# A four-layer graph network: 1563 columns of edges in place of 1568, and 13 columns per softmax layer fetched row by row by SyncE

**Profile.** The page is one execution under the profiler, slowest core; times in us unless marked ns, Lnnn a source line. Parts: engine busy times, 40 slices in busy tenths (PEclk is TensorE's granted clock), DMA queues, the critical chain, the costliest instruction groups (busy, mean ns, idle before and its releaser), DMA issues. The chain is left out here.

```text
span 13405.4 us, 94250 instructions
## 1 busy us (share of the span) xinstructions
PE 5140.7 (38%) x26901; PEld 3464.6 (26%) x26901; DVE 5114.0 (38%) x16881; ACT 2301.6 (17%) x6620; POOL 9729.5 (73%) x10218
## 2 busy tenths in 40 slices
PE   7766662466665000000044544655646511000002
PEld 5555552244443000000022323333323310000002
DVE  9866763466665232332301010010000052445543
ACT  1433331244442000000011111111111100000000
POOL 1777777777777777777677777777777767777775
PEclk6877776677876555555555555555555555555555
DMA  1222222122211122222111111111111151222222
GB/s 39 64 51 56 51 56 80 44 58 58 58 55 43 44 53 54 56 57 51 36 32 33 28 34 27 28 34 28 29 33 28 23 172 28 72 74 75 63 75 66
DMA packets 900941, 685.61 MB, mean 51 GB/s; under 512 B 672652, under 2 KB 830476, under 8 KB 889676
## 3 DMA queue, kind: packets, MB, share of 16 engines
q1 hardware_dynamic: 570780, 487.64, 12.0%
q0 software_dynamic: 326560, 191.43, 8.8%
q10 hardware_dynamic: 3088, 0.51, 0.0%
HBM read 373.74 MB, written 305.14 MB: 51 GB/s over the span
## 5 line engine op out<-in xcount | busy, mean ns | idle before, releaser
L600 POOL DMA_INDIRECT rec<-slot,place x1568 | 1510.9, 964 | 491.1 <-issue 473.5
L1385 POOL DMA_INDIRECT flow<-message,turn x1568 | 1502.7, 958 | 500.5 <-issue 478.1
L1054 POOL DMA_INDIRECT l1got<-table,far x1568 | 1498.2, 956 | 500.9 <-issue 500.9
L964 POOL DMA_INDIRECT got<-table,far x1568 | 1488.5, 949 | 496.2 <-issue 477.6
L1054 POOL DMA_INDIRECT l3got<-table,far x1568 | 1481.0, 945 | 499.9 <-issue 499.9
L1377 POOL DMA_INDIRECT comb<-table,far x1568 | 1480.6, 944 | 477.9 <-issue 477.9
L1150 PE MATMUL banks<-fix_diag,ones 128*128 128x512 f32 x4 | 4.2, 1142 | 4263.4 <-DVE fix_diag L1174 4263.4
L1410 DVE COPY message<-far 128x56 int32<-128x56 int32 x28 | 7.1, 255 | 3129.3 <-DMA flow<-message,turn 3129.2
L1456 PE MATMUL banks<-ident,comb 128*80 128x128 f32 x1568 | 404.1, 416 | 1840.7 <-DMA comb<-table,far 1840.7
L1150 PEld LDWEIGHTS banks<-fix_diag,ones 128*128 128x128 f32 x4 | 1.0, 310 | 4264.7 <-DVE fix_diag L1174 4264.7
L1456 PEld LDWEIGHTS banks<-ident,comb 128*80 128x80 f32 x1568 | 296.5, 207 | 1897.1 <-issue 1863.6
(11 more groups left out here) (319 smaller groups left out, 13296.9 us busy)
## 6 DMA issues: line engine op xcount, KB each, us to landing
sums<-l3out SPq DMA_DIRECT2D x28, 3808.0 KB, 11.4
rank0row<-lows SPq DMA_DIRECT2D x56, 896.0 KB
rank1row<-lows SPq DMA_DIRECT2D x56, 896.0 KB
sums<-l1out SPq DMA_DIRECT2D x28, 1120.0 KB, 4.5
spread<-zeros SPq DMA_DIRECT2D x126, 224.0 KB
came<-flow SPq DMA_DIRECT2D x14, 1904.0 KB, 12.0
rec<-slot,place POOLq DMA_INDIRECT x1568
got<-table,far POOLq DMA_INDIRECT x1568
```

Of the source, the lines that this page charges most:

```text
L600: pool.indirect_dma_start(rec, bass.IndirectOffsetOnAxis(ap=place[u][:, j:j + 1], axis=0), slots[u][:, j, :], None).then_inc(s_put[u], 16)
L964: pool.indirect_dma_start(got[i % 3][:, j, :], None, table0, bass.IndirectOffsetOnAxis(ap=far[0][:, i * CW + j:i * CW + j + 1], axis=0))\
L1054: pool.indirect_dma_start(self.gots[i % 2][:, j, :], None, self.table, bass.IndirectOffsetOnAxis(ap=far[self.k][:, i * CW + j:i * CW + j + ...
L1385: pool.indirect_dma_start(flow, bass.IndirectOffsetOnAxis(ap=turn[:, at:at + 1], axis=0), message[(i - 1) % 2][:, j, :], None).then_inc(s_ ...
```

**Timings so far.**

| | us |
|---|---|
| median of 3 runs | 13396.0 |
| lowest, highest | 13378.67, 13407.12 |
| the profiled execution | 13407.23 |
| its span | 13405.4 |
| GpSimd busy | 9729.5 (73% of the span) |
| TensorE matmuls busy | 5140.7 (38%) |
| VectorE busy | 5114.0 (38%) |
| ScalarE busy | 2301.6 (17%) |

**Task.**

```python
h = relu(layernorm(x))
# L0: mean of neighbours
summed = segment_sum(h[src], dst);  x += relu(concat(h, summed / max(cnt, 1)) @ W + b)
# L1: attention, 4 heads of 8
scores = einsum('ehd,ehd->eh', q[dst], k[src]) / sqrt(8)
e = exp(scores - segment_max(scores, dst)[dst])
x += h + (segment_sum(e * v[src], dst) / segment_sum(e, dst)) @ Wo
# L2: two edge MLPs, summed by dst and by src
fwd_agg = segment_sum(mlp(concat(h[dst], h[src], attr)), dst)
bwd_agg = segment_sum(mlp(concat(h[src], h[dst], attr)), src)
x += mlp(concat(fwd_agg, bwd_agg))
# L3: attention over src, 4 heads of 32, score from two scalars per node
e = leaky_relu(a_src[src] + a_dst[dst], 0.2);  att = segment_softmax(e, src)
x += mean_heads(segment_sum(att * hp[dst], src)) + bias
```

**Patch.**

`NC` becomes 1563 = ceil(200000 / 128); tiles and the sorting stages keep `NT` = 1568 columns. Pieces have the widths 56 x 26, 40, 36, 31 in place of 56 x 28, and all waits and slices go by them. In the scatter of layer 2, GpSimd waits for messages by groups of 4 columns. In the softmax passes the scanned near rows go into PSUM, not back in place. In 13 pieces per softmax pass (i = 1, 3, ..., 25) the last column is left out of GpSimd's gathers; SyncE fetches its 128 rows with 128 DMAs of one row each, the row numbers loaded from SBUF into registers eight at a time, from a tile that a transpose on TensorE fills at the start of the pass.

```diff
-NC = 1568
+NC = -(-E // P)
+NT = 1568
 CW = 56
-PC = NC // CW
+WIDTHS = [CW] * 26 + [40, 36, 31]
+PC = len(WIDTHS)
...
+        LINES = 26
 class SoftPass:
-                self.weight = [psum[2 + u][:, 0:CW * HEADS]... for u in range(2)]
-                self.mask, self.reset = psum[4][:, 0:CW], psum[5][:, 0:CW]
+                self.weight = [psum[u][:, CW * HEADS:2 * CW * HEADS]... for u in range(2)]
+                self.mask, self.reset = psum[2][:, 0:CW], psum[2][:, CW:2 * CW]
+                self.near = banks[:, 4:8, :].rearrange("p b w -> p (b w)")[:, 0:CW * NW].rearrange("p (c w) -> p c w", w=NW)
+                self.s_rows = [sem(f"{name}_rows{u}") for u in range(2)]
+                self.columns, self.lined = sb(name + "_columns", [P, LINES], F32, c), sb(name + "_lined", [LINES, P], I32, c)
...
+            def by_rows(self, i):
+                return i % 2 == 1 and i < LINES
+
+            def sp_rows(self, sp, i, some_rows):
+                u = i % 2
+                for first in some_rows:
+                    _, names = nc.values_load_multi_w_load_instructions(self.lined[i:i + 1, first:first + 8], engines=[mybir.EngineType.SP])
+                    for p, name in zip(range(first, first + 8), names):
+                        sp.dma_start(self.gots[u][p:p + 1, CW - 1, :], self.table[bass.ds(name, 1), :]).then_inc(self.s_rows[i // 2 % 2], 16)
+
+            def sp_near(self, sp, i):
+                if i >= 2:
+                    sp.wait_ge(self.s_scored, i - 1)
+                sp.dma_start(self.nears[i % 2][:, 0:WIDTHS[i], :], by_edge(self.spread_d, i)).then_inc(self.s_near[i % 2], 16)
+
+            def sp_store(self, sp, i):
+                sp.wait_ge(self.s_sums, i + 1)
+                sp.dma_start(by_edge(self.sums, i), self.outs[i % 2][:, 0:WIDTHS[i], :]).then_inc(self.s_kept[i % 2], 16)
+
             def sp(self, sp):
                 sp.wait_ge(self.s_spread, NB * 16)
...
+                self.sp_near(sp, 0)
+                self.sp_near(sp, 1)
+                sp.wait_ge(self.s_lined, 2)
+                for i in range(PC):
+                    rows = self.by_rows(i)
+                    if rows:
                         if i >= 2:
+                            sp.wait_ge(self.s_used, i - 1)
+                        self.sp_rows(sp, i, range(0, 32, 8))
+                    if 2 <= i + 1 < PC:
+                        self.sp_near(sp, i + 1)
+                    if rows:
+                        self.sp_rows(sp, i, range(32, 64, 8))
+                    if i:
+                        self.sp_store(sp, i - 1)
+                    if rows:
+                        self.sp_rows(sp, i, range(64, P, 8))
...
             def pool(self, pool):
-                    for j in range(CW):
+                    for j in range(WIDTHS[i] - 1 if self.by_rows(i) else WIDTHS[i]):
...
             def dve(self, dve, score, value):
-                        ins = dve.tensor_tensor_scan(nr[:, :, f], mask, nr[:, :, f], 0.0, ALU.mult, ALU.add)
+                        ins = dve.tensor_tensor_scan(nr[:, :, f], mask, loaded[:, :, f], 0.0, ALU.mult, ALU.add)
...
-                    dve.wait_ge(self.s_got[u], (i // 2 + 1) * (16 * CW))
-                    score(dve, link, nr, got, self.score).then_inc(self.s_scored, 1)
+                    dve.wait_ge(self.s_got[u], landed(i, 2) - 16 * sum(self.by_rows(j) for j in range(u, i + 1, 2)))
+                    if self.by_rows(i):
+                        dve.wait_ge(self.s_rows[i // 2 % 2], (i // 4 + 1) * (16 * P))
+                    score(dve, link, nr, got, loaded, to).then_inc(self.s_scored, 1)
...
-            def score1(dve, link, nr, got, to):
-                link(dve.tensor_tensor(nr[:, :, :], nr[:, :, :], got[:, :, 0:D], ALU.mult))
+            def score1(dve, link, nr, got, product, to):
+                link(dve.tensor_tensor(product, nr, got[:, :, 0:D], ALU.mult))
...
 # layer 2, GpSimd
-                            pool.wait_ge(s_out2, i * PG)
                             pool.wait_ge(s_ids, i)
-                            for j in range(CW):
-                                at = (i - 1) * CW + j
+                            for j in range(WIDTHS[i - 1]):
+                                at = piece(i - 1).start + j
+                                if j % GC == 0:
+                                    pool.wait_ge(s_out2, group(i - 1) + j // GC + 1)
```

More of the change, by code:

```diff
@@ L27 @@
 HG = 8
-GR = NC // GC
+GR = NT // GC
 SC = 28
-SL = NC // SC
+SL = NT // SC
 SG = SC // GC
@@ L116, in gnn_kernel @@
         Hs = sb("Hs", [P, NBP, D], F32)
[L117 to L120, removed]
+        near = [sb(f"near{k}", [P, NT], I32) for k in range(2)]
+        far = [sb(f"far{k}", [P, NT], I32) for k in range(2)]
+        keep = [sb(f"keep{k}", [P, NT], BF16) for k in range(2)]
+        turn = sb("turn", [P, NT], I32)
         iof = sb("iof", [P, P], F32)
@@ L193, in width @@
             def width(self, n):
-                return min(P, NC - n * P)
+                return min(P, NT - n * P)
             def pe(self, pe):
@@ L231, in node_tables @@
             link(dve.scalar_tensor_tensor(last[:, :], seed[k][:, :], -1.0, count[k][:, :], ALU.add, ALU.add))
-            link(dve.tensor_scalar(lasti[k][:, :], last[:, :], 0.0, None, ALU.max))
+            link(dve.tensor_scalar(lasti[k][:, :], last[:, :], 0.0, float(ER - 1), ALU.max, ALU.min))
             link(dve.tensor_scalar(first[:, :], seed[k][:, :], dump[:, 0:1], None, ALU.subtract))
@@ L434, in gnn_kernel @@
         with Scope() as c:
-            idso = [sb(f"idso{k}", [P, NC], I32, c) for k in range(2)]
-            low = [sb(f"low{k}", [P, NC], BF16, c) for k in range(2)]
-            high = [sb(f"high{k}", [P, NC], BF16, c) for k in range(2)]
+            idso = [sb(f"idso{k}", [P, NT], I32, c) for k in range(2)]
+            low = [sb(f"low{k}", [P, NT], BF16, c) for k in range(2)]
+            high = [sb(f"high{k}", [P, NT], BF16, c) for k in range(2)]
             hots0 = Hots("rank0", c, low[0], high[0], 4, GC, bank_steps(0))
@@ L552, in gnn_kernel, with columns, put_total @@
             ea_r = edge_attr.bitcast(I32)[EFULL * NC:E, :].unsqueeze(0)
-            ZP = NC // 14
+            ZP = -(-NC // 14)
+            def columns(s):
+                return min(SC, NC - s * SC)
+            def put_total(s):
+                return sum(16 * columns(i) for i in range(s % RECS, s + 1, RECS))
             with nc.Block() as block:
@@ L562, in _ @@
                         if s >= RECS:
[L563 to L566, removed]
+                            sp.wait_ge(s_put[u], put_total(s - RECS))
+                        at, m = slice(s * SC, s * SC + columns(s)), columns(s)
+                        sp.dma_start(slots[u][0:EVEN, 0:m, 2:RW], ea_v[0:EVEN, at, :]).then_inc(s_attr[u], 16)
+                        sp.dma_start(slots[u][EVEN:EFULL, 0:m, 2:RW], ea_v[EVEN:EFULL, at, :]).then_inc(s_attr[u], 16)
                         n = min(SC, max(EPART - s * SC, 0))
@@ L598, in _ @@
                             pool.wait_ge(rank0.pos, g + 1)
-                            for j in range(g % SG * GC, (g % SG + 1) * GC):
+                            for j in range(g % SG * GC, min((g % SG + 1) * GC, columns(s))):
                                 pool.indirect_dma_start(rec, bass.IndirectOffsetOnAxis(ap=place[u][:, j:j + 1], axis=0),
@@ L683, in dve_second @@
                 k, e = self.k, self.edge
-                link(dve.tensor_scalar(self.same[:, :], near[k][:, :], e[:, 0:1], None, ALU.is_equal))
+                link(dve.tensor_scalar(self.same[:, :], near[k][:, 0:NC], e[:, 0:1], None, ALU.is_equal))
                 link(dve.tensor_reduce(self.length[:, :], self.same[:, :], X, ALU.add))
@@ L696, in piece, with landed, in_slot @@
         def piece(i):
-            return slice(i * CW, (i + 1) * CW)
+            return slice(sum(WIDTHS[:i]), sum(WIDTHS[:i + 1]))
+        def landed(i, ring):
+            return sum(16 * WIDTHS[j] for j in range(i % ring, i + 1, ring))
+        def in_slot(u, ring):
+            return len(range(u, PC, ring))
         def by_edge(t, i):
@@ L915, in gnn_kernel @@
             carry = tail[:, 0:D]
[L916 to L920, removed]
+            low = sb("low_b", [P, NT], BF16, c)
+            high = sb("high_b", [P, NT], BF16, c)
+            low32 = sb("low32_b", [P, NT], I32, c)
+            high32 = sb("high32_b", [P, NT], I32, c)
+            lowf = sb("lowf_b", [P, NT], F32, c)
             hots = Hots("rank1", c, low, high, 4, GC, bank_steps(1))
@@ L941, in _ @@
                             sp.wait_ge(s_taken, i - 2)
-                        sp.dma_start(back[i % 3][:, :, :], rec.rearrange("(p c) w -> p c w", c=NC)[:, piece(i), :]).then_inc(s_back[i % 3], 16)
+                        sp.dma_start(back[i % 3][:, 0:WIDTHS[i], :], rec.rearrange("(p c) w -> p c w", c=NC)[:, piece(i), :]).then_inc(s_back[i % 3], 16)
                     turned1.sp(sp)
@@ L962, in _ @@
```

(107 more changed lines are left out.)

136 lines of the change are left out of this document (72 added, 64 removed).

**Estimate beforehand.** GpSimd's back-to-back issue of one indirect DMA per column was taken to bound every edge pass. The terms summed to 13396 - 71 - 45 - 40 = 13240 us, range 13180 to 13350 us.

**Outcome.** Run time went down by 1.2%.

The changed kernel takes 13236.07 us (median of 4 runs, 13234.52 to 13236.82); the kernel before, with one more run, 13399.31 us. The ratio is 0.988, 95% interval 0.9863 to 0.9898: 163 us less. The profiled executions have spans of 13235.0 and 13405.4 us.

The account below looks back on a forecast made before the run.

Parts of the forecast that it names:

- Columns: GpSimd's edge passes: 5 columns fewer in six passes and 13 in two, 56 x 1.27 = 71 us.
- The PSUM operand: First softmax pass: product reads one operand from PSUM, ending a GpSimd issue delay of about 1.75 us; 28 pieces, about 45 us.
- Ends of passes: Shorter last pieces, 56 to 31 columns, and group waits: some 18 and 8 us in softmax passes, 15 elsewhere; about 40 us.
- SyncE's rows: Softmax passes: 128 row fetches per taken column at 0.6 to 1.0 us each, 77 to 128 us, fit beside loads and stores.
- The rival: Softmax passes: rows cost 1.3 us or more, GpSimd waits for buffers, about 13600 us; chance of over 0.2% slower 0.17.

**Why the prediction was right in its total, and wrong in one term.**

**The main cause.** Every edge pass is a chain of GpSimd issues of 1.249 us per column (1.263 us where it scatters), and the change takes issues, delays between them and waits out of that chain. The kernel went from 13399 to 13236 us, 163 us. The largest part is 56 gathers fewer, 70 us. The parts, each put back alone:

| part | us | from |
|---|---|---|
| 5 columns fewer in 6 passes | 37.5 | 30 x 1.249 |
| 26 columns fetched by SyncE | 32.5 | 26 x 1.249 |
| the delay at every second piece, smaller with 55 gathers | 34 | row fetches taken away: 66.4 slower, less 32.5 |
| near rows in PSUM | 18 | put back in SBUF: 13253.8 |
| short last pieces | 28 | 1568 columns in full pieces: 65.8 slower, less 37.5 |
| waits by group in layer 2 | 15 | one wait per piece: 13251.1 |
| sum | 165 | 163 measured |

That the sum meets the total so closely is in part chance. The kernel before was itself 13394 to 13406 us from round to round, and one part is missing: GpSimd's wait of 10.7 us at the last piece of layer 2's scatter. Short last pieces take it away, and waits by group take it away too, so undoing one of them does not bring it back. The traces give 158.5 us for the same six rows (37.5, 32.5, 33.2, 16.2, 27.4 and 11.7 us), and with that wait 169 us, against 170.4 us between the two profiled spans.

**Columns: right.** The prediction took 56 gathers off the chain, 71 us. By the cadence of the gathers, 1.249 us, they are 70 us. Its 1.27 us came from layer 0's total, which holds one wait of 18.6 us at the start of the pass.

**The PSUM operand: the term that was mis-sized, and the step that failed.** The prediction took an idle of 2.06 us of GpSimd beside VectorE's product of two SBUF tiles (2.02 us long), in the first softmax pass of the kernel before, for a delay by that product, and put 45 us on moving one input to PSUM, as if it came at all 28 pieces (28 x 1.75 us would even be 49 us). The trace of the kernel before has an idle of that length at 13 of them. The two lines that it was read from also fit the product badly: by the usual 0.30 us of idle the gather was due at 6223.72 us, before the product started at 6223.77, and it went ahead at 6225.48, while the product still ran until 6225.79. With the scanned near rows back in SBUF the kernel takes 13253.8 us: the move is worth 18 us (16.2 us by the traces). Two things stood side by side in that trace. The product does hold up a gather: with both inputs in SBUF a gather under it lasts up to 1.79 us, with one in PSUM 0.94 us. The Trainium skill, "SBUF — State Buffer", section "Who interferes with whom", states that a VectorE instruction with two SBUF inputs contends with a GpSimd instruction that reads SBUF. The trace agrees, with these 1.79 and 0.94 us. But the idle of 2.06 us was another delay, as it stands unchanged at 2.05 us with the input in PSUM when GpSimd gathers all columns, and at 1.99 us in the second softmax pass, where VectorE's first instruction lasts 0.39 us.

**A gain that was not foreseen made up for it.** That the total came out is luck here: 45 us were forecast for the operand, and 18 us came from it and 33 us from something else, the idle of 2.06 us itself. It is a delay that comes at the second gather of every second piece, 13 times per softmax pass, 1.7 us each. Leaving one column in every second piece to SyncE makes a pair of pieces 111 gathers in place of 112, and the delay falls to 0.5 us. Row fetches are not what does it: with no row fetches at all and pieces of 56 and 55 columns in turn, the kernel took 13271.5 us, against 13302.5 us with no row fetches and pieces of 56, and GpSimd's idle time fell by 16.4 and 16.8 us in the two passes. So the 26 columns of SyncE brought 66 us in place of the 33 us that they were credited with: with all rows gathered by GpSimd the kernel took 13302.5 us. What in the chip makes the delay stays open. It is not the work of VectorE's instructions. The gather started 1.7 us after the first of them whether that one was 2.02 or 0.39 us long. And in the second pass of the changed kernel the short delays stand at the same positions as in the first, each 4 to 6 us before VectorE takes up the piece (a gather 0.47 us late at 11936.7 us, VectorE's start at 11941.8 us). The other passes, with the same 56 gathers per piece, have no idle that comes back at every second piece.

**Ends of passes: right in sum, not in its split.** Predicted were about 40 us for short last pieces and waits by group; measured are 28 + 15 = 43 us, and the wait at the last piece of layer 2's scatter, 10.7 us, that either of them removes. Of the 40 us, 26 us were put on the softmax passes, where GpSimd's wait before the two repairs went from 72.8 to 52.2 us, 21 us. The 15 us put on everything else were some 28 us: 22 us of waits for messages and 6 us at the other repairs (27.5 to 21.6 us).

**SyncE's rows: right where they lie, too generous above.** The prediction gave 0.6 to 1.0 us per row, from issues of 0.33 and 0.75 us, and called all of it hidden. A row takes 0.51 us in the first and 0.59 us in the second softmax pass and is hidden: GpSimd never waits for it. But 1.0 us would not have been: with each row fetched twice, 0.91 us per row, GpSimd stood still for 213 us and the kernel took 13448 us. The rival, that a row of 1.3 us makes the kernel slower, was thus a real way with too high a threshold. Its sum was also wrong: 26 pairs x 20 us less 156 us is 364 us more than 13396 us, 13760 us and not the 13600 us given. In the second pass the chain of two pieces holds more than SyncE's own time: after the last row come the scores and 132 scans of the piece, 36 us, before its sums can be stored, and the next rows wait behind that store in SyncE's order. 117 us of rows, 36 us of VectorE and some 4 us of stores and loads give 157 us, against 139 us of gathers.

**What to carry to other kernels.**

Where one engine issues transfers at a fixed cadence, count the issues, and let an engine that waits take some; check the helper with its whole chain (issue, landing, use, the store ahead of the next issue) against the time of the stage, not its own busy time. An idle gap beside an instruction of another engine is not yet its fault: look for the same gap in a stage where that instruction is short, before the gain is put on its operands. And where a gap comes at the same place of every second piece, a piece that is one shorter is worth a run: here it took 33 us off, for a reason that is still open. When parts of a change are undone one by one, look for a wait that either of two parts removes; it shows in neither run.

**What was not expected of the hardware.**

GpSimd's gathers lost 1.7 us at the second gather of every second piece when two pieces held 112 gathers, and 0.5 us at the third gather when they held 111, in both softmax passes, with row fetches by SyncE and without. One load of eight registers from SBUF took SyncE 0.79 us (0.69 at least), and a one-row transfer from an address in a register 0.228 us to issue, less than a third of the 0.75 us that an issue with 28 rows of one partition took in the sorting stage of the kernel before.
